# Token graph: ScalarE scales ahead of issuing loads, norms and weight products inside the batch loop

### Which function is being tuned?

```python
def _L0_tok_ref(seq_inputs, emb_table, W_in, b_oah):
    A_in = _pos_graph(seq_inputs)      # equal ids, lower triangle, columns divided by their sums
    pe = _get_pos_emb(seq_inputs, emb_table)         # emb_table[(length - position) * mask]
    nrm = jnp.sqrt(jnp.sum(pe * pe, axis=1, keepdims=True))
    pe = pe / jnp.maximum(nrm, EPS)
    h_n = jnp.einsum('bth,oh->bto', pe, W_in)
    return jnp.einsum('bji,bjh->bih', A_in, h_n) + b_oah

h = _L0_tok_ref(x, ...)
h = h + _L0_attn_ref(_layernorm(h), Wq, Wk, Wv, Wo)
h = h + _L0_ffn_ref(_layernorm(h), ...)              # scores take sx Wq Wk^T sx, sx = h hl_w + hl_b
```

### Which lines change?

ScalarE's round now scales pair `it-2` first and issues the loads of pair `it` after that. The norms, `products_a` and `products_b` are called from inside TensorE's and VectorE's rounds, at the start of the round after the one that is named in the new argument: on TensorE at the start of rounds 2, 4 and 6, on VectorE at the start of rounds 2, 5 and 7. The products write the PSUM banks 2 and 3 instead of 4 to 7, and TensorE's wait for `done` is gone.

```diff
--- before.py
+++ after.py
@@ -106,10 +106,12 @@
         step(it, it % 2)
 
 
-def rounds_out(pairs, stages):
+def rounds_out(pairs, stages, behind=None):
 
     last = max(late for late, _ in stages)
     for it in range(pairs + last):
+        if behind and it - 1 in behind:
+            behind[it - 1]()
         for late, f in stages:
             if 0 <= it - late < pairs:
                 for u in range(2):
@@ -252,14 +254,14 @@
                     dve.tensor_scalar(y, x, bit[:, 1, k:k + 1], None, ALU.mult).then_inc(S["half"], 1)
                     dve.wait_ge(S["half"], i + 1)
                     dve.scalar_tensor_tensor(y[:, n:2 * T], x[:, 0:2 * T - n], bit[:, 0, k:k + 1], y[:, n:2 * T], ALU.mult, ALU.add).then_inc(S["placed"], 1)
-                dve.wait_ge(S["ps_placed"], 1)
-                dve.tensor_copy(placed_t[:].rearrange("p c b -> p (c b)"), ps[2][:, 0:2 * B]).then_inc(S["placed_t"], 1)
-                dve.wait_ge(S["ps_sums"], 1)
-                dve.tensor_scalar(inv[:], ps[3][:, 0:B // 2], 1e-24, None, ALU.max).then_inc(S["sums"], 1)
                 dve.wait_ge(S["key_t"], 1)
                 dve.wait_ge(S["consts"], 16)
-                W.vector_a(dve)
-                W.vector_b(dve)
+
+                def norms():
+                    dve.wait_ge(S["ps_placed"], 1)
+                    dve.tensor_copy(placed_t[:].rearrange("p c b -> p (c b)"), ps[2][:, 0:2 * B]).then_inc(S["placed_t"], 1)
+                    dve.wait_ge(S["ps_sums"], 1)
+                    dve.tensor_scalar(inv[:], ps[3][:, 0:B // 2], 1e-24, None, ALU.max).then_inc(S["sums"], 1)
 
                 def graph(it, g, u, s):
 
@@ -295,7 +297,8 @@
                         dve.wait_ge(S["stats"], g + 1)
                         ln.moments(dve, g // 8)
 
-                rounds_out(NG // 2, [(0, graph), (1, mean), (2, store), (3, statistics)])
+                rounds_out(NG // 2, [(0, graph), (1, mean), (2, store), (3, statistics)],
+                           {1: norms, 4: lambda: W.vector_a(dve), 6: lambda: W.vector_b(dve)})
 
             @block.scalar
             def _(act):
@@ -321,7 +324,7 @@
                                               scale=inv[:, bass.ds(2 * g + p, 1)])
                     ins_.then_inc(S["xt"], 1)
 
-                rounds(act, NG // 2, [(0, lambda it, g, u, s: fetch(act, it, g, u, s, 1)), (2, turned)])
+                rounds(act, NG // 2, [(2, turned), (0, lambda it, g, u, s: fetch(act, it, g, u, s, 1))])
 
             @block.tensor
             def _(pe):
@@ -331,25 +334,27 @@
                 pe.transpose(ps[0][0:1, 0:B], cnt[:, 1:2], ident).then_inc(S["ps_count"], 1)
                 pe.wait_ge(S["idf"], 1)
                 pe.transpose(ps[1][:, 0:B], idf[:], ident).then_inc(S["ps_id"], 1)
-                pe.wait_ge(S["sq0"], 2)
-                pe.wait_ge(S["row"], 1)
-                pe.wait_ge(S["placed"], 8)
-                for c in range(2):
-                    m = pe.transpose(ps[2][:, c * B:(c + 1) * B], placed[:, 0, c * T:(c + 1) * T], ident)
-                m.then_inc(S["ps_placed"], 1)
-                pe.wait_ge(S["placed_t"], 1)
-                pe.wait_ge(S["rows2"], 1)
-                pairs = row[0:1, :].rearrange("o (p k) -> o k p", k=2)
-                used = placed_t[:].rearrange("j c (p k) -> j c k p", k=2)
-                for k in range(2):
-                    r = slice(k * H, (k + 1) * H)
-                    pe.matmul(ps[3][r, 0:B // 2], sq0[0:1, r], pairs[:, k, :], start=True, stop=False)
-                    pe.matmul(ps[3][r, 0:B // 2], rows2[:, 0, :], used[:, 0, k, :], start=False, stop=False)
-                    m = pe.matmul(ps[3][r, 0:B // 2], rows2[:, 1, :], used[:, 1, k, :], start=False, stop=True)
-                m.then_inc(S["ps_sums"], 1)
-                W.products_a(pe)
-                W.products_b(pe)
-                pe.wait_ge(W.S["done"], 1)
+                def norms():
+                    pe.wait_ge(S["sq0"], 2)
+                    pe.wait_ge(S["row"], 1)
+                    pe.wait_ge(S["placed"], 8)
+                    for c in range(2):
+                        m = pe.transpose(ps[2][:, c * B:(c + 1) * B], placed[:, 0, c * T:(c + 1) * T], ident)
+                    m.then_inc(S["ps_placed"], 1)
+                    pe.wait_ge(S["placed_t"], 1)
+                    pe.wait_ge(S["rows2"], 1)
+                    pairs = row[0:1, :].rearrange("o (p k) -> o k p", k=2)
+                    used = placed_t[:].rearrange("j c (p k) -> j c k p", k=2)
+                    for k in range(2):
+                        r = slice(k * H, (k + 1) * H)
+                        pe.matmul(ps[3][r, 0:B // 2], sq0[0:1, r], pairs[:, k, :], start=True, stop=False)
+                        pe.matmul(ps[3][r, 0:B // 2], rows2[:, 0, :], used[:, 0, k, :], start=False, stop=False)
+                        m = pe.matmul(ps[3][r, 0:B // 2], rows2[:, 1, :], used[:, 1, k, :], start=False, stop=True)
+                    m.then_inc(S["ps_sums"], 1)
+
+                def weights():
+                    pe.wait_ge(S["sums"], 1)
+                    W.products_a(pe)
                 pe.wait_ge(S["weights"], 64)
                 pe.wait_ge(S["id_t"], 1)
                 pe.wait_ge(S["row_i"], 1)
@@ -378,7 +383,7 @@
                         m = pe.matmul(ps[6 + u][:, p * 128:(p + 1) * 128], xt[:, u, p, :], w_in[:], start=True, stop=True)
                     m.then_inc(S["ps_h"], 1)
 
-                rounds_out(NG // 2, [(2, turn), (1, gather), (2, project)])
+                rounds_out(NG // 2, [(2, turn), (1, gather), (2, project)], {1: norms, 3: weights, 5: lambda: W.products_b(pe)})
 
 
 
@@ -419,23 +424,23 @@
     def products_a(self, pe):
         pe.wait_ge(self.S["in"], self.loaded)
         for k in range(NH * NE):
-            pe.matmul(self.ps[4][0:D, k * D:(k + 1) * D], self.wq_o[:, k, :], self.wk_o[:, k // NE, :], start=True, stop=True)
+            pe.matmul(self.ps[2][0:D, k * D:(k + 1) * D], self.wq_o[:, k, :], self.wk_o[:, k // NE, :], start=True, stop=True)
         for k in range(2):
             r = slice(k * H, (k + 1) * H)
-            pe.matmul(self.ps[5][r, 0:H], self.w4[:, 0, :], self.w4[:, 1, :], start=True, stop=True)
-            m = pe.matmul(self.ps[5][r, H:2 * H], self.w4[:, 2, :], self.w4[:, 3, :], start=True, stop=True)
+            pe.matmul(self.ps[3][r, 0:H], self.w4[:, 0, :], self.w4[:, 1, :], start=True, stop=True)
+            m = pe.matmul(self.ps[3][r, H:2 * H], self.w4[:, 2, :], self.w4[:, 3, :], start=True, stop=True)
         m.then_inc(self.S["ps_a"], 1)
 
     def vector_a(self, dve):
         dve.wait_ge(self.S["zeroed"], 5)
         dve.wait_ge(self.S["ps_a"], 1)
         dve.tensor_scalar(self.qk_d[:].rearrange("d n e c -> d (n e) c")[:, :, 0:D],
-                          self.ps[4][0:D, 0:NH * NE * D].rearrange("d (k c) -> d k c", c=D), float(D) ** 0.5, None,
+                          self.ps[2][0:D, 0:NH * NE * D].rearrange("d (k c) -> d k c", c=D), float(D) ** 0.5, None,
                           ALU.mult).then_inc(self.S["qk_d"], 1)
         for k in range(2):
             r = slice(k * H, (k + 1) * H)
-            dve.tensor_copy(self.w_qk[r, r], self.ps[5][r, 0:H]).then_inc(self.S["built"], 1)
-            dve.tensor_copy(self.w_vo[r, r], self.ps[5][r, H:2 * H]).then_inc(self.S["built"], 1)
+            dve.tensor_copy(self.w_qk[r, r], self.ps[3][r, 0:H]).then_inc(self.S["built"], 1)
+            dve.tensor_copy(self.w_vo[r, r], self.ps[3][r, H:2 * H]).then_inc(self.S["built"], 1)
 
     def products_b(self, pe):
         hl_d, qk_d, ps = self.hl_d, self.qk_d, self.ps
@@ -444,11 +449,11 @@
         for n in range(NH):
             for r in range(2):
                 rows = slice(r * H, (r + 1) * H)
-                pe.matmul(ps[6][rows, n * 128:(n + 1) * 128], hl_d[:, n, 0:H], qk_d[:, n].rearrange("d e c -> d (e c)"), start=True, stop=True)
-                pe.matmul(ps[7][rows, n * D:(n + 1) * D], hl_d[:, n, 0:H], self.wv_d[:, n, :], start=True, stop=True)
-            pe.matmul(ps[5][:, n * D:(n + 1) * D], hl_d[:, n, H:H + 128], self.wv_d[:, n, :], start=True, stop=True)
+                pe.matmul(ps[2][rows, n * 128:(n + 1) * 128], hl_d[:, n, 0:H], qk_d[:, n].rearrange("d e c -> d (e c)"), start=True, stop=True)
+                pe.matmul(ps[3][rows, n * D:(n + 1) * D], hl_d[:, n, 0:H], self.wv_d[:, n, :], start=True, stop=True)
+            pe.matmul(ps[3][:, 128 + n * D:128 + (n + 1) * D], hl_d[:, n, H:H + 128], self.wv_d[:, n, :], start=True, stop=True)
             for e in range(NE):
-                m = pe.matmul(ps[7][32 * n:32 * n + 32, H + e:H + e + 1], qk_d[:, n, e, :], hl_d[:, n, H:H + 1], start=True, stop=True)
+                m = pe.matmul(ps[3][32 * n:32 * n + 32, H + e:H + e + 1], qk_d[:, n, e, :], hl_d[:, n, H:H + 1], start=True, stop=True)
         m.then_inc(self.S["ps_b"], 1)
 
     def vector_b(self, dve):
@@ -457,10 +462,10 @@
```

(8 more changed lines are left out.)

### What did one profiled run look like?

The page is one execution under the profiler, slowest core; times in us unless marked ns, Lnnn a source line. Parts: engine busy times, 40 slices in busy tenths (PEclk is TensorE's granted clock), DMA queues, the critical chain, the costliest instruction groups (busy, mean ns, idle before and its releaser), DMA issues.

```text
span 1033.5 us, 24935 instructions
## 1 busy us (share of the span) xinstructions
PE 937.5 (91%) x8968; PEld 606.7 (59%) x8968; DVE 778.8 (75%) x2259; ACT 506.7 (49%) x916; POOL 284.9 (28%) x401
## 2 busy tenths in 40 slices
PE   2877969976999999999999999999999999868885
PEld 1877959974555555555555555555555555435554
DVE  4588846676778888888888888888888887737775
ACT  0111233333556555655566556655655565426663
POOL 3000044411023223322332233223322332243443
PEclk9986589997999999999999999999999999969997
DMA  4255300000000000000000000000000000000112
GB/s 111 79 126 128 98 2 2 1 1 22 14 23 14 13 14 23 14 13 14 23 14 13 14 23 14 13 14 23 14 14 14 23 14 14 3 0 21 48 45 52
DMA packets 52853, 29.07 MB, mean 28 GB/s; under 512 B 41954, under 2 KB 44402, under 8 KB 52738
## 3 DMA queue, kind: packets, MB, share of 16 engines
q1 hardware_dynamic: 40194, 20.82, 8.2%
q10 hardware_dynamic: 12544, 6.71, 2.5%
HBM read 13.87 MB, written 4.19 MB: 17 GB/s over the span
## 4 chain that ended last, share of the span: by engine, by line
PE 68%; DVE 3%; issue 2%; POOL 2%; ACT 1%; SPq 0%; DMA 0%; POOLq 0%; ACTq 0%
PE bank L1054 13%; PE bank L1066 12%; PE bank L1073 11%; PE bank L1042 9%; PE bank L1028 7%; PE bank L1058 3%; PE bank L1043 3%; PE bank L1010 2%; POOL c_qk L1237 2%; PE bank L1018 2%; PE bank L1371 2%; PE bank L1385 1%; PE bank L1364 1%; DVE c_qk L1257 1%; ACT c_p L950 1%
## 5 line engine op out<-in xcount | busy, mean ns | idle before, releaser
L950 ACT ACTIVATE c_p<-bank 128x1024 f32<-128x1024 f32 x256 | 248.1, 1021 | 250.2 <-PE bank L1058 250.2
L804 DVE TENSOR_REDUCE c_nmax<-bank 128x4 f32<-128x512 f32 (+3 forms) x512 | 226.1, 484 | 56.1 <-PE bank L1043 54.1
L744 POOL TENSOR_TENSOR c_oz<-c_oz,c_gs 128x256 f32<-128x256 f32 x128 | 78.3, 645 | 485.8 <-DVE c_gs L846 485.8
L1054 PE MATMUL bank<-c_qk 32*128 32x512 f32 x1024 | 146.0, 640 | 1.1 <-DMA c_qk<-c_nmax_t 1.1
L1042 PE MATMUL bank<-c_kbd,c_qk 128*128 128x512 bf16 (+3 forms) x512 | 137.9, 309 | 2.5 <-DVE c_nmax L804 2.5
L1066 PE MATMUL bank<-c_p,c_v 128*32 128x512 f32 x1024 | 136.4, 604 | 4.0 <-ACT c_p L950 3.9
L1073 PE MATMUL bank<-w_sel,c_om 128*128 128x84 f32 x1024 | 137.4, 277 | 0.8 <-DVE c_om L813 0.8
L1073 PEld LDWEIGHTS bank<-w_sel,c_om 128*128 128x128 f32 x1024 | 124.1, 191 | 18.1 <-DVE c_om L813 1.7
L1054 PEld LDWEIGHTS bank<-c_qk 32*128 32x128 f32 x1024 | 40.0, 182 | 107.8 <-ACT c_qk L936 50.3
L813 DVE TENSOR_TENSOR c_om<-bank,c_live 128x512 f32<-128x512 f32 x128 | 88.1, 688 | 18.7 <-PE bank L1066 12.1
L1043 PE MATMUL bank<-w_tri,w_onehot 128*128 128x128 bf16 x512 | 94.7, 217 | 0.0
(11 more groups left out here) (190 smaller groups left out, 1439.4 us busy)
## 6 DMA issues: line engine op xcount, KB each, us to landing
c_kbd<-c_qk SPq DMA_DIRECT2D x128, 64.0 KB, 2.0
a_id_rows<-in_x SPq DMA_DIRECT2D x16, 256.0 KB, 3.4
a_id_rows<-in_x ACTq DMA_DIRECT2D x16, 256.0 KB, 3.6
c_qk<-c_nmax_t SPq DMA_DIRECT2D x256, 4.0 KB
out_h<-c_qk SPq DMA_DIRECT2D x16, 256.0 KB, 2.6
a_pe_rows<-in_table SPq DMA_DIRECT2D x64, 32.0 KB, 2.5
a_pe_rows<-in_table ACTq DMA_DIRECT2D x64, 32.0 KB, 2.5
cst<-in_consts SPq DMA_DIRECT2D x1, 642.0 KB, 4.6
```

The costliest lines, as they stand in the source:

```text
L744: i = pool.tensor_tensor(o, o, w.to_broadcast([T, NE, NH, D]), ALU.mult)
L804: i = dve.tensor_reduce(nmax[:, u, b // 2, :, b % 2, a], MB[(3 * b + j) % 2][:, at:at + NH * w] .rearrange("p (n w) -> p n w", n=NH), X, A ...
L950: act.activation(P[:, b % 2, 2 * h:2 * h + 2, :].rearrange("p n c -> p (n c)"), banks[:, 2 * h * 512:(2 * h + 2) * 512], ACT.Exp).then_inc ...
L1054: pe.matmul(ps[n], K[r, q, b, :], Q[r, q, b, :], start=True, stop=False, skip_group_check=True)
```

### What were the times without the change?

| what | before |
|---|---|
| time, median of 3 runs | 1036.1 us (1035.51 to 1036.18) |
| profiled execution: its own time | 1035.35 us |
| profiled execution: its span | 1033.5 us |
| mean granted TensorE clock | 0.951 |
| TensorE busy over the span | 937.5 us (91%) |
| VectorE busy over the span | 778.8 us (75%) |
| ScalarE busy over the span | 506.7 us (49%) |
| token graph's last instruction, start | 135.73 us |
| 40 to 50 us: TensorE, VectorE, ScalarE busy | 8.97, 6.82, 2.80 us; granted clock 1.00 |
| 80 to 100 us: TensorE, VectorE, ScalarE busy | 15.70, 16.85, 4.34 us; granted clock 0.67 |
| 100 to 120 us: TensorE, VectorE, ScalarE busy | 18.18, 17.58, 3.65 us; granted clock 0.59 |
| 160 to 200 us (next stage): TensorE busy | 40.00 us; granted clock 1.00 |

### What did the forecast say?

ScalarE was taken to set the token graph's pace at 6.32 us a round, TensorE having little slack. Terms of -9 + 5 + 1.5 - 1 = -3.5 us gave 1032.6 us, range 1027.5 to 1038.

### What happened to the run time?

Run time went up by 1.1%.

The kernel after the change takes 1047.63 us (median of 4 runs, 1046.16 to 1050.52) against 1036.14 us before (4 runs, 1035.51 to 1038.15): the ratio is 1.0112, with a 95% interval of 1.0092 to 1.0131. It is slower by about 11.5 us. The profiled execution after took 1046.16 us with a span of 1044.3 us, 10.8 us longer than the 1033.5 us of before.

The account below looks back on a forecast made before the run.

Parts of the forecast that it names:

- The earlier start: Token graph start: ScalarE's first reload was put at 28.3 us instead of 37.50, about 9 us earlier.
- keeps that sum: Token graph: swapping the halves of ScalarE's round leaves its sum of 6.32 us, so no faster steady round.
- second batch of weight products: Token graph rounds: standing between TensorE's rounds, these products make ScalarE wait for transposes, a loss of 5 us.
- The first batch: Token graph rounds: the first weight products cost some 1.5 us more, VectorE's copies mostly hide.
- The tail: Token graph end: the last loads need no scaling ahead of their gather, about 1 us shorter.
- Later stages should only shift: Stages after the token graph: they only move in time, with no gain or loss counted.
- The way to the other side: Token graph: loop of scaling, loads, gather, project, transposes at 6.7 us a round, about 1039 us; slower by over 0.2%: 0.20.

### Why was the prediction wrong?

The change made the kernel slower because the swap on ScalarE, scaling ahead of the loads, closed a chain of waits, from one load of ids to the next, within a single round. Put alone into the kernel before, the swap costs 14 us (1052.19 against 1038.21); the moves of norms and weight products alone gain 4.9 us (1033.32). Their sum is a loss of 9.1 us. The whole change took 1047.63 us, which is 11.5 us above the kernel before as measured beside it (1036.14) and 9.4 us above the 1038.21 measured beside the two parts, so these times do not show a loss beyond the sum. The earlier start is smaller with the swap in, as the first reload (a load of ids that ScalarE issues into a buffer used before) must then also wait for norms and scaling: it starts at 27.21 us, and with the moves alone at 23.08.

**The step that failed** was that swapping the two halves of ScalarE's round "keeps that sum", so that the round stays at 6.3 us. The sum of ScalarE's work did stay, 1.14 us of scaling and some 5 us of issuing. What changed is how soon a chain of waits comes back to a load. In both kernels the scaling waits for transposes, these wait for `mean` on VectorE, and `mean` stands in program order behind the `graph` of newer ids. Before, the scaling was the last half of its round and so stood ahead of the loads of the round after: by program order the chain from one load of ids came back to a load two rounds later, and it had time to spare. The trace before shows it:

```profile
100.15 0.37 ACTq L171 DMA_DIRECT2D a_id_rows<-in_x  x1
...
103.41 2.18 DVE L269 SCALAR_TENSOR_TENSOR a_rel<-a_id_rows,a_key_t,cst 128x128 f32<-128x128 int32 x8
...
107.29 1.06 PE L370 MATMUL bank<-cst,a_agg 128*128 128x128 f32 x4
```

The ids issued at 100.15 us go into `graph` at 103.41, and the transposes behind it start at 107.29; ScalarE, still issuing, takes them up at 111.46 and issues the next load at 112.53, two rounds after the first. Now the scaling stands ahead of the loads of its own round, and the transposes that it waits for stand behind the `graph` of the ids that ScalarE issued one round before. The chain of load (3.3 to 3.5 us from its issue to the start of `graph`), `graph`, `mean`, transposes and scaling has to pass in every round. It takes 7.2 to 7.5 us, longer than ScalarE's own 6.2. The rounds from the fifth reload to the last took 7.33 us instead of 6.18, which is 10.4 us over nine of them. In the trace before, `graph` waited for ids only twice, 1.6 us in all; the order of the program had the sign of it, as any such wait of `graph` passes on to `mean`.

The Trainium skill states, on the page "PSUM — Partial Sum Buffer", section "Engine vs sequencer instructions", that the queues of ScalarE and VectorE are strict FIFO. The trace agrees: VectorE sat idle for 2.04 us ahead of `graph` at 109.12 us, while the gathering product that the `mean` behind it needed was done by 108.40.

**The other terms.** The earlier start was right in kind and nearly in size: the first reload, at 37.50 us before, was put at 28.3 us, and came at 27.21. The price of the second batch of weight products inside the rounds was counted at 5 us; with the moves alone it measured 7.1 us. In the whole change the reloads around them were 13.1 us apart, 5.8 more than a round there. The first batch was to cost 1.5 us; in the whole change the reloads around them were 7.16 us apart, no more than any other round, and with the moves alone 8.06, 1.7 more than a round there. The tail was to shrink by 1 us; from the last reload to the start of the next stage it grew from 17.68 to 18.13 us. "Later stages should only shift" missed 1.5 us: the first use of the scores in the ReLU attention began 11.82 us into that stage instead of 10.51. That start took 11.52 and 11.89 us in the other two kernels with the moves (the moves alone, and the whole change with `mean` ahead of `graph`), and 11.03 with the swap alone, so most of it seems to come with the moves. In the whole change the matmuls there stayed at a slower pace for longer: the second pair of products with `w_qk` took 1.06 us, before 0.77. Why is open.

By the traces: -1.5 us at the fifth reload (61.42 against 62.93), +10.4 in nine rounds, +0.4 in the tail, +1.5 in the stages behind, 10.8 us in all, as the spans differ.

**The way to the other side** that the prediction named was a loop as well, from scaling through loads, gather and project back to the transposes, at 6.7 us a round and 1039 us in all. That was the wrong path. With the change left whole and `mean` alone put ahead of `graph` on VectorE, that loop is still there, and rounds take 6.30 us and the kernel 1033.26 us. The loop that counted goes through the ids and never enters a gather. What the other would cost with every gather at 3.52 us is not shown, as some gathers in that kernel ran faster (1.1 us for eight of the 16).

**The TensorE clock** was a candidate, since it was granted at 0.50 from 60 to 140 us after and at 0.59 to 0.82 before. It is not the cause: with the swap alone the records show 1.00, the 2.4 GHz level, from 40 to 140 us, and rounds of 7.23 us; with the moves alone 0.59, and rounds of 6.33 us. Nor is it the pace of the matmuls themselves: in the kernel before, two rounds with gathers at 3.51 and 3.52 us took 6.38 and 6.03 us (reloads at 106.15, 112.53 and 118.56).

### What carries over to other kernels?

Before two halves of an engine's round are swapped, ask what each half waits for, not only how long it takes: a load that is put behind a wait inherits everything that this wait stands for, on every engine in its program order. Follow the chain until it comes back to a load, and count the rounds that it has passed: its length over that number of rounds is the least that a round can take, whatever each engine's own sum is. Here the chain of some 7.2 us did no harm over two rounds and set the pace over one. Such a loop need not be opened where it was closed: a swap of two steps on VectorE, with no work saved, took the round from 7.3 to 6.3 us.

### What did the runs show of the hardware?

The granted clock in the records and the pace of the matmuls did not go together in this stage. With the swap alone the clock is granted at 1.00, and the 16 gathering instructions of a round take 3.52 us; in the whole change it is granted at 0.50, and they take 3.51 to 3.52. From 20 to 50 us in the kernel before it is granted at 1.00, and they took 3.52 to 3.65 us; at 52.11 us, 2.04, where the clock reads 0.83 (50 to 60 us).

```profile
80.00:100.00 20.00, 18.18 (x79) 16.40 (x80) 14.04 (x66) 3.76 (x12) 0.00 (x0) 1.00 0.40 109
100.00:120.00 20.00, 17.73 (x79) 15.66 (x77) 16.58 (x78) 3.76 (x12) 0.00 (x0) 1.00 0.37 99
```

```profile
80.00:100.00 20.00, 17.79 (x78) 15.71 (x78) 15.72 (x76) 3.75 (x12) 0.00 (x0) 0.50 0.40 99
100.00:120.00 20.00, 17.52 (x77) 15.44 (x76) 14.71 (x67) 3.20 (x11) 0.00 (x0) 0.50 0.45 113
```

The first fence is the windows of the kernel with the swap alone, the second those of the whole change: the same TensorE busy time, 17.5 to 18.2 us of 20, at either clock. The Trainium skill, page "TensorE: Matmul & The Clock Gate", section "Seeing it yourself", warns that the trace's clock events have been seen to be unreliable on trn2; these windows agree with that. For the pace, the rows to read are the durations of equal matmuls and the times between their starts: from a round's gathers to the projecting product behind them it is 3.30 us with the swap alone (95.99 to 99.29) and 3.31 in the whole change (97.61 to 100.92).
